# Layer 0 attention: key blocks in pairs, denominators in four bands, low queries in row halves, reciprocals by transfers

### Which function is being tuned?

```python
# layer 0 attention: b = 2, n = 512 queries, s = 1024 keys, 16 heads of 64, all float32
q = (lat @ Wq).reshape(b, n, HEADS, DHEAD).transpose(0, 2, 1, 3)
k, v = jnp.split(ctx @ Wkv, 2, axis=-1)        # then split into heads the same way
k = apply_rope(k, cos[None, None], sin[None, None])
attn = jnp.einsum('bhnd,bhsd->bhns', q, k) * scale
attn = jnp.clip(attn, -11.0, 11.0)
attn = jax.nn.softmax(attn, axis=-1)
out = jnp.einsum('bhns,bhsd->bhnd', attn, v)
return out.transpose(0, 2, 1, 3).reshape(b, n, INNER) @ Wo + bo
```

### What was edited?

Four things are altered in this stage, and nothing elsewhere. The score loop goes over pairs of key blocks: the four matmuls with the high queries over 128 rows, then the four with the low queries, each over the 64 rows of its own head's high keys alone (before, they ran over 128 rows, and so the low queries were also multiplied with the low keys; this product is no longer computed). The value matmuls of a pair follow each other, and then one set of ones matmuls in four bands of 32 columns, one for each head and block of the pair. The denominators of both bands go to DRAM, come back as 128 rows of 4, are added and inverted there, go to DRAM again and are spread over 64 rows for each head. VectorE, ScalarE and SyncE have a new order to suit.

```diff
+    PAIRS = NC_ // 2
-    PROJECT_AT = (0, 1, 4, 4, 6)
+    PROJECT_AT = (0, 0, 2, 2, 3)
...
+            def turn_denominators(n):
+                sp.wait_ge(den_copied, n + 2)
+                sp.dma_start(den_rows, den[0:P:32, :]).then_inc(den_stored, 16)
+                sp.wait_ge(den_stored, 16 * n + 16)
+                sp.dma_start(den_t[:, :, :, :].rearrange("p h u c -> p (h u) c"),
+                             den_rows.rearrange("r (p c) -> p r c", p=P)).then_inc(den_turned, 16)
+
+            def spread_reciprocals(n):
+                sp.wait_ge(rden_ready, n + 1)
+                sp.dma_start(rden_rows.rearrange("h (p c) -> p h c", p=P), rden_t[:, :, :]).then_inc(rden_stored, 16)
+                sp.wait_ge(rden_stored, 16 * n + 16)
+                for h in range(2):
+                    sp.dma_start(rden[64 * h:64 * h + 64, :], rden_rows[h].partition_broadcast(64)
+                                 ).then_inc(rden_spread, 16)
...
-                pe.wait_ge(exp_done, NC_ * n + t + 1)
-                for h in range(2):
-                    for part, q in enumerate((q_hi, q_lo)):
-                        ins = nc.tensor.matmul(ps[:, 2 * (t % 2) + h, :], k_parts[:, p, h, t * P:(t + 1) * P],
-                                               q[:, p, h, :], start=(part == 0), stop=(part == 1))
-                ins.then_inc(scored, 1)
+                for t in (2 * i, 2 * i + 1):
+                    pe.wait_ge(exp_done, NC_ * n + t + 1)
+                    for h in range(2):
+                        nc.tensor.matmul(ps[:, 2 * (t % 2) + h, :], k_parts[:, p, h, t * P:(t + 1) * P],
+                                         q_hi[:, p, h, :], start=True, stop=False)
+                for t in (2 * i, 2 * i + 1):
+                    for h in range(2):
+                        own = slice(64 * h, 64 * h + 64)
+                        ins = nc.tensor.matmul(ps[:, 2 * (t % 2) + h, :], k_parts[own, p, h, t * P:(t + 1) * P],
+                                               q_lo[own, p, h, :], start=False, stop=True)
+                    ins.then_inc(scored, 1)
...
-                for h in range(2):
-                    ins = nc.tensor.matmul(ps[64 * h:64 * h + 64, 7, :], ones[:, 0:64],
-                                           probs[:, t % SLOTS, h * NQ:(h + 1) * NQ], start=(t == 0), stop=(t == NC_ - 1))
-                ins.then_inc(pv_done, 1)
+                    for u in range(2):
+                        band = 64 * h + 32 * u
+                        ins = nc.tensor.matmul(ps[band:band + 32, 7, :], ones[:, 0:32],
+                                               probs[:, (2 * i + u) % SLOTS, h * NQ:(h + 1) * NQ],
+                                               start=(i == 0), stop=(i == PAIRS - 1))
+                ins.then_inc(pv_done, 2)
...
-                    for half in range(2):
-                        ins = nc.vector.scalar_tensor_tensor(
-                            q_lo[64 * half:64 * half + 64, p, h, :], ps[own, 4, :], SCALE,
-                            q_hi[own, p, h, :].bitcast(F32), ALU.mult, ALU.subtract)
+                    ins = nc.vector.scalar_tensor_tensor(q_lo[own, p, h, :], ps[own, 4, :], SCALE,
+                                                         q_hi[own, p, h, :].bitcast(F32), ALU.mult, ALU.subtract)
...
+            def reciprocals(n):
+                dve.wait_ge(den_turned, 16 * n + 16)
+                nc.vector.tensor_tensor(rden_t[:, :, :], den_t[:, :, 0, :], den_t[:, :, 1, :], ALU.add).then_inc(den_added, 1)
+                dve.wait_ge(den_added, n + 1)
+                nc.vector.reciprocal(rden_t[:, :, :], rden_t[:, :, :]).then_inc(rden_ready, 1)
+
             def finish(n, b, g):
-                dve.wait_ge(o_done, n + 1)
-                dve.wait_ge(den_copied, n + 2)
-                nc.vector.reciprocal(rden[:, :], den[:, :]).then_inc(rden_ready, 1)
-                dve.wait_ge(rden_ready, n + 1)
+                dve.wait_ge(rden_spread, 32 * n + 32)
                 dve.wait_ge(o_copied, n + 2)
```

More of the change, by code:

```diff
@@ L356, in rope_attention @@
     SLOTS = 4
-    PROJECT_AT = (0, 1, 4, 4, 6)
-    LOW_QUERIES_AT, ROTATE_AT, LOW_KEYS_AT, FINISH_AT = 1, (2, 4), (5, 6), 6
-    HIGH_QUERIES_AT, HIGH_KEYS_AT, VALUES_AT = 0, (3, 5), (4, 6)
+    PAIRS = NC_ // 2
+    PROJECT_AT = (0, 0, 2, 2, 3)
     with Stage(nc, name) as s:
@@ L369, in rope_attention @@
         o_raw, rden = s.sb("o_raw", [P, NQ]), s.sb("rden", [P, NQ])
-        den = s.sb("den", [P, NQ])
+        den, den_t, rden_t = s.sb("den", [P, NQ]), s.sb("den_t", [P, 2, 2, NQ // P]), s.sb("rden_t", [P, 2, NQ // P])
+        den_rows = nc.dram_tensor(name + "_den_rows", (4, NQ), F32).ap()
+        rden_rows = nc.dram_tensor(name + "_rden_rows", (2, NQ), F32).ap()
         tables, negated = s.sem("tables"), s.sem("negated")
@@ L386, in rope_attention @@
         o_copied, den_copied = s.sem("o_copied"), s.sem("den_copied")
+        den_stored, den_turned, den_added = s.sem("den_stored"), s.sem("den_turned"), s.sem("den_added")
+        rden_stored, rden_spread = s.sem("rden_stored"), s.sem("rden_spread")
         rden_ready, o_done = s.sem("rden_ready"), s.sem("o_done")
@@ L408, in _ @@
                 sp.dma_start(sin[32 * j:32 * j + 32, :], sin_dram).then_inc(tables, 16)
[L409 to L414, removed]
+            def turn_denominators(n):
[11 more added lines that the diff above has]
+                                 ).then_inc(rden_spread, 16)
+            for n in range(B * G + 4):
+                if n >= 4:
+                    turn_denominators(n - 4)
+                    spread_reciprocals(n - 4)
+                if n < B * G:
+                    sp.wait_ge(w_free, n + 1)
+                    sp.dma_start(w[:, n % 2, :, :, :], w_dram[n % G:n % G + 1].rearrange("a p k c n -> (a p) k c n")
+                                 ).then_inc(w_loaded[n % 2], 16)
         @block.tensor
@@ L444, in project, with scores, value_products @@
                     nc.tensor.sem_inc(w_free, 1)
-            def scores(n, p, t):
-                if t == 0:
+            def scores(n, p, i):
+                if i == 0:
                     pe.wait_ge(q_ready, n + 1)
                     pe.wait_ge(k_ready, NH * n + 1)
-                if t == NC_ // NH:
+                if i == PAIRS // NH:
                     pe.wait_ge(k_ready, NH * n + NH)
-                pe.wait_ge(exp_done, NC_ * n + t + 1)
-                for h in range(2):
-                    for part, q in enumerate((q_hi, q_lo)):
-                        ins = nc.tensor.matmul(ps[:, 2 * (t % 2) + h, :], k_parts[:, p, h, t * P:(t + 1) * P],
-                                               q[:, p, h, :], start=(part == 0), stop=(part == 1))
-                ins.then_inc(scored, 1)
-            def value_product(n, p, t):
-                if t == 0:
+                for t in (2 * i, 2 * i + 1):
[9 more added lines that the diff above has]
+                    ins.then_inc(scored, 1)
+            def value_products(n, p, i):
+                if i == 0:
                     pe.wait_ge(v_ready, 2 * n + 4)
@@ L463, in value_product @@
                     pe.wait_ge(den_copied, n + 1)
-                pe.wait_ge(clip_done, NC_ * n + t + 1 + SLOTS)
-                for h in range(2):
-                    nc.tensor.matmul(ps[64 * h:64 * h + 64, 6, :], v[:, p, t, 64 * h:64 * h + 64],
-                                     probs[:, t % SLOTS, h * NQ:(h + 1) * NQ], start=(t == 0), stop=(t == NC_ - 1))
-                for h in range(2):
-                    ins = nc.tensor.matmul(ps[64 * h:64 * h + 64, 7, :], ones[:, 0:64],
-                                           probs[:, t % SLOTS, h * NQ:(h + 1) * NQ], start=(t == 0), stop=(t == NC_ - 1))
-                ins.then_inc(pv_done, 1)
+                for t in (2 * i, 2 * i + 1):
+                    pe.wait_ge(clip_done, NC_ * n + t + 1 + SLOTS)
+                    for h in range(2):
+                        nc.tensor.matmul(ps[64 * h:64 * h + 64, 6, :], v[:, p, t, 64 * h:64 * h + 64],
+                                         probs[:, t % SLOTS, h * NQ:(h + 1) * NQ], start=(t == 0), stop=(t == NC_ - 1))
+                for h in range(2):
+                    for u in range(2):
[4 more added lines that the diff above has]
+                ins.then_inc(pv_done, 2)
             def first():
@@ L481, in step @@
             def step(n, b, g, p, last, after):
[L482 to L485, removed]
+                for i in range(PAIRS):
+                    scores(n, p, i)
+                    if i > 0:
+                        value_products(n, p, i - 1)
                     elif last is not None:
-                        value_product(n - 1, 1 - p, NC_ - 2 + t)
+                        value_products(n - 1, 1 - p, PAIRS - 1)
                     if after is not None:
                         for unit in range(5):
-                            if t == PROJECT_AT[unit]:
+                            if i == PROJECT_AT[unit]:
```

(47 more changed lines are left out.)

### Where does the old version spend its time?

How to read it: one execution, slowest core, us unless ns; L and a number is a source line. 1 busy time by engine, 2 the same in 40 slices (tenths; PEclk the granted TensorE clock), 3 DMA queues, 4 the chain that set the end, 5 groups by cost and what they waited for, 6 DMA issues and landing times. The chain is left out here.

```text
span 3484.4 us, 37704 instructions
## 1 busy us (share of the span) xinstructions
PE 2558.5 (73%) x12065; PEld 1618.6 (46%) x12066; DVE 2113.5 (61%) x4913; ACT 1431.6 (41%) x2245; POOL 423.8 (12%) x228
## 2 busy tenths in 40 slices
PE   2999999536366666665499459788785896899598
PEld 1444444324233333333499435455443775454387
DVE  4667666575777777753366435665654565676377
ACT  1444444111677887773244122221251231266221
POOL 0000000002000000000477302111100211100021
PEclk8999999767677777776699779999797997899799
DMA  1000000206011111000366200000420110631010
GB/s 57 14 14 9 14 14 0 87 5 209 9 25 25 25 25 25 7 1 8 120 205 201 79 28 1 0 0 0 141 65 23 42 42 14 187 89 41 29 41 30
DMA packets 72294, 170.09 MB, mean 49 GB/s; under 512 B 10185, under 2 KB 38865, under 8 KB 68689
## 3 DMA queue, kind: packets, MB, share of 16 engines
q1 hardware_dynamic: 70608, 164.11, 15.9%
q0 software_dynamic: 1536, 4.20, 0.4%
HBM read 129.09 MB, written 38.80 MB: 48 GB/s over the span
## 5 line engine op out<-in xcount | busy, mean ns | idle before, releaser
L1449 ACT ACTIVATE l1a_over_s<-l1a_sc_s,l1a_minus_step_s 128x1024 bf16<-128x1024 f32 x256 | 290.0, 1139 | 3.5 <-DVE l1a_minus_step_s L1323 2.2
L1263 DVE MAX8 l1a_cand_s<-ps 128x8 f32<-128x128 f32 x1024 | 213.2, 284 | 70.5 <-PE ps L1158 67.2
L1191 PE MATMUL ps<-l1a_probs_s,l1h_v_s 128*32 128x256 f32 x1024 | 124.3, 574 | 158.6 <-ACT l1a_probs_s L1457 157.4
L1435 ACT ACTIVATE l1a_sc_s<-ps,l1a_minus_tau_s 128x1024 f32<-128x1024 f32 x128 | 141.9, 1112 | 139.6 <-DVE l1a_minus_tau_s L1292 53.4
L976 DVE TENSOR_REDUCE l3a_shift_s<-ps 128x1 f32<-128x1024 f32 x128 | 150.2, 1219 | 50.6 <-PE ps L893 50.6
L538 DVE TENSOR_SCALAR l0a_probs_s<-l0a_probs_s 128x1024 f32<-128x1024 f32 x128 | 88.5, 691 | 150.5 <-ACT l0a_probs_s L605 150.0
L605 ACT ACTIVATE l0a_probs_s<-ps 128x1024 f32<-128x1024 f32 x128 | 131.1, 1024 | 104.5 <-PE ps L455 103.3
L1158 PE MATMUL ps<-l1h_ka_s,l1h_qa_s 128*128 128x512 f32 x256 | 132.0, 559 | 56.3 <-DVE l1a_cand_s L1263 46.2
L1037 ACT ACTIVATE l3a_probs_s<-ps 128x512 f32<-128x512 f32 x256 | 132.8, 603 | 87.0 <-PE ps L909 86.7
L1914 PE MATMUL ps<-m1e_x_part_s,m1e_up_part_s 128*128 128x256 f32 x1152 | 151.9, 290 | 13.9 <-POOL m1e_up_part_s L2094 12.3
L1914 PEld LDWEIGHTS ps<-m1e_x_part_s,m1e_up_part_s 128*128 128x128 f32 x1152 | 144.6, 196 | 17.3 <-POOL m1e_up_part_s L2094 15.4
(11 more groups left out here) (574 smaller groups left out, 5698.9 us busy)
## 6 DMA issues: line engine op xcount, KB each, us to landing
m1e_up_s<-m_up SPq DMA_DIRECT2D x32, 768.0 KB, 4.3
m1e_down_s<-m_down SPq DMA_DIRECT2D x16, 768.0 KB, 4.4
l1h_ka_s<-l_k_parts SPq DMA_DIRECT2D x16, 512.0 KB, 8.0
l3h_ka_s<-l_k_parts SPq DMA_DIRECT2D x16, 512.0 KB, 7.9
l0a_w_s<-l_w SPq DMA_DIRECT2D x16, 384.0 KB, 3.0
m3ew_up_s<-m_up SPq DMA_DIRECT2D x6, 768.0 KB, 4.3
m_sorted<-ones SPq DMA_DIRECT2D x1, 4096.0 KB, 16.6
l1h_qa_s<-l_q_parts SPq DMA_DIRECT2D x16, 256.0 KB, 6.1
```

Of the source, the lines that this page charges most:

```text
L1191: ins = nc.tensor.matmul(ps[32 * h:32 * h + 32, VALUES, 0:HALF], v[:, n % 2, t, h, :], probs[:, t % 4, h * HALF:(h + 1) * HALF], start=(t ...
L1263: ins = nc.vector.max(cand[:, r, 8 * (c + j * 4):8 * (c + j * 4) + 8], ps[:, A0 + f % 2, c * P:(c + 1) * P])
L1435: nc.scalar.activation(sc[:, r, :], ps[:, PAIR + 2 * (place % 2):PAIR + 2 * (place % 2) + 2, :].rearrange("p a n -> p (a n)"), ACT.Relu, b ...
L1449: nc.scalar.activation(over[:, done % 2, :], sc[:, r, :], ACT.Relu, bias=minus_step[:, r:r + 1], accum_out=total[:, i, r:r + 1]).then_inc( ...
```

### How fast was the old version?

| what | us |
|---|---|
| median of three runs | 3491.04 (3489.39 to 3491.08) |
| the profiled execution | 3486.16, its span 3484.4 |
| one group's period in the attention of layer 0 (352.00 to 385.05) | 33.05 |
| busy in this period: TensorE, VectorE, ScalarE | 32.90, 23.08, 15.26 |
| value matmuls of layer 0, L466, busy in all | 138.0 (x512) |
| ones matmuls, L469 | 131.6 (x512) |
| score matmuls with high, low queries, L455 | 122.5, 101.1 (x256 each) |
| reciprocals, L544 | 53.6 (x16, 3352 ns each) |
| a weight load of 384 KB, from issue to landing | 3.0 |

### What was predicted before the run?

TensorE was taken to bound the changed stage; 3491 less 96 for the pairs over 16 groups plus 6 for the transfers at the end gave 3401 us, 8 in 10 between 3380 and 3434.

### Faster or slower?

Run time went down by 2.2%.

The changed kernel takes 3412.44 us, median of four runs (3409.52 to 3415.49), against 3490.22 (3488.63 to 3491.08) before: 77.8 us less, a ratio of 0.9776 (95% interval 0.9762 to 0.9791). 3401 us was forecast. The profiled execution took 3412.49 us with a span of 3410.7.

What follows compares the result with a forecast made beforehand.

Steps and rivals of the forecast that it cites:

- TensorE bounds the stage, before and after: Changed stage: TensorE busy 32.90 of a group's 33.05 us, so its own time decides; VectorE, falling to about 19, still fits.
- A pair gets 1.5 us shorter: Pair of key blocks: ones, low queries and fewer shape changes together save about 1.5 us, 6.0 a group.
- the forecast of 96 us for the walk over the key blocks: Whole stage: 6.0 us saved a group makes 96 us over 16 groups; a group would last 27 us.
- The bands: Ones matmuls of a pair: four bands of 32 columns run side by side, 0.99 us where 1.92 was paid, 0.93 less.
- Low queries over row halves: Low-query matmuls of a pair: the four take two steps of 0.23 us in place of four, 0.46 less.
- the new change of shape: Score matmuls of a pair: the new change to 64 rows costs an estimated 0.1 us.
- The walk in pairs by itself: Order of matmuls on TensorE: half as many changes between shapes gain some 0.2 us a pair.
- Row halves run side by side: Low-query matmuls: the two row halves were assumed to overlap, which no row showed; worth 0.46 us a pair.
- the 29 us by which the forecast would have risen: Low-query matmuls: if row halves don't overlap, 29 us come back and the kernel takes 3430 us.
- The new order leaves TensorE no waits: Whole stage: condition for TensorE's own time to decide; no size was given to it.
- The transfers stay hidden except at the end, 6 us there: Denominators: transfers have most of a group's period; behind the last group four in sequence replace a 3.35 us reciprocal, 6 us more.

### Why was the prediction right, and where it missed?

The main cause of the result is that TensorE, which bounds this stage, gets through a pair of key blocks in 4.66 us in place of 5.98. With the ones matmuls alone put back from four bands of 32 columns to halves of 64, the kernel took 3461.35 us in place of 3412.44: the bands are 45 us of the 72 by which the stage got shorter, or 49 of the 78 by medians.

- *TensorE bounds the stage, before and after: right.* It is busy in 27.57 of a group's 27.88 us. With the reciprocals on VectorE and no transfers, VectorE had 5.7 us more to do in a group, and the stage took 453.6 us against 454.0.
- *A pair gets 1.5 us shorter: right in mechanism, wrong in size; it was 1.32.* This term made the forecast of 96 us for the walk over the key blocks, where 64 times 1.32 is 84. Its parts were sized wrongly in both directions. The bands were priced at 0.93 and are worth 0.73: I took 0.96 us as the price of a set of ones, but this held the change to the next shape, which two sets behind each other pay once; and the bands of 32 columns are themselves a change of shape behind the values in halves of 64, which the sum left out. Low queries over row halves were priced at 0.46, less an estimated 0.1 for the new change of shape; with them back on 128 rows a pair's scores took 2.05 us in place of 1.80, so they are worth 0.25 net, and the change costs 0.2. The walk in pairs by itself was priced at 0.2, for half as many changes of shape; with bands and row halves both put back, a pair took 5.62 us in place of 5.98, so it is worth 0.36. 0.73 + 0.25 + 0.36 is 1.34, against the 1.32 read.
- *Row halves run side by side: right, though no row had shown it.* With all four low-query matmuls of a pair on one row half they took 1.12 us in place of 0.67, and the stage 29.1 us more, the 29 us by which the forecast would have risen.
- *The new order leaves TensorE no waits: the step that failed.* It stood as a condition, and no term of the sum was set aside for it. Behind a group's last projection TensorE waits for its own matmuls to end before it frees the weights. From this projection to the next score it took 2.20 us before. The change put the wait right in front of the next group's start, and there it takes 2.36 to 2.98, over 15 seams 6.2 us more. With the wait placed behind the next scores every seam took 1.80, and the kernel 3399.70 us. The dear seams are those at which the loop over groups is entered, turned or left; since the same seams cost 1.80 with the wait moved, the loop alone is not the cause. Why the wait costs more there was not tested.
- *The transfers stay hidden except at the end, 6 us there: right.* The last group's way from denominators to multiplication is 9.95 us, 6.4 more than before. VectorE came to no harm from them: before the last group, the denominators were there when it asked for them, but for one short wait of 0.49 us at the last group but one.

In sum, for the profiled stage: -84 for the pairs, +6.2 for the seams, +6.4 for the end is -71.4; read is 454.0 - 526.0 = -72.0. The medians are 78 apart. Of the rest, 1.9 us lie ahead of the stage in the two profiles, and 4 are the distance of the kernel before's profiled execution from its median; no row places these. That the forecast came within 11 us is in part luck: errors of 0.20 us on the bands and 0.11 on the row halves met one of 0.16 on the pairs the other way, and the 6 us outside the stage offset the 6 us at the seams.

Two places of the Trainium skill bear on this. The same matmuls took 0.36 us a pair less with half the changes of shape. The Trainium skill's page "TensorEngine Tiling (Array Packing)", section "Tiling Modes", Key Properties, says that a change of tiling mode drains TensorE; the traces agree in that every change had a price, of 0.1 to 0.2 us.

With the low-query matmuls ordered by head in the kernel's text, two neighbours on one row half ahead of two on the other, the kernel took 3413.00 us against 3412.44, and the four 0.67 us as before. The Trainium skill's page "TensorE: Matmul & The Clock Gate", section "Part 3: Packing small matmuls — row/col tiling", says that matmuls start strictly in program order; by that, the four would have taken three steps of 0.23 us, an estimated 15 us more in all. The measurement differs from that as far as the order of the text goes, and decides: in all 64 pairs the first of the second head started ahead of the second of the first, as the semaphore increments in the trace show. Whether the chip changed the order, or a step before it, is not shown by any row.

### What carries over to other kernels?

Where TensorE bounds, price a set of matmuls from the start of it to the start of the next, and count the changes between tile shapes apart from the matmuls: merging sets of one shape gained 0.36 us a pair with no work removed, and packing into bands or halves gives back 0.1 to 0.2 us for each new change. A wait of TensorE for its own matmuls belongs behind work that is already queued; moved there, it gave 12 us in this kernel, about a quarter of what the bands gained. Work taken off an engine that doesn't bound brings no time by itself: with the reciprocals on VectorE and without the four transfers the stage was as long, 453.6 us against 454.0.

### What did the hardware show that was not expected?

Four matmuls over 64 rows took 0.67 us whether the halves alternated in the kernel's text or came two and two, but 1.12 us when all lay on one half: overlap needs two halves in use, and the order of the text did not matter, as the matmuls started in twos, one of each half, in both cases. The change to row halves cost 0.2 us a pair, about what a full score matmul takes (0.23).
